# Block maxima of a sparse attention: groups of four heads, and four slots in every step

**Trace summary.** One profiled execution on the slowest core, in us unless ns is written; L12 is line 12 of the kernel. 1 busy time (PEld: TensorE's weight loads), 2 busy tenths in 40 slices (PEclk: granted clock), 3 DMA queues, 4 the chain that ended last, 5 costly groups with the idle time before them and its releaser, 6 DMA issues.

```text
span 1063.4 us, 31141 instructions
## 1 busy us (share of the span) xinstructions
PE 841.4 (79%) x11038; PEld 593.4 (56%) x11039; DVE 653.9 (61%) x1468; ACT 452.0 (43%) x787; POOL 323.5 (30%) x313
## 2 busy tenths in 40 slices
PE   2998676888887888788887676785299679999992
PEld 1564332555554454445555465674189558888881
DVE  5662576767675767667671267674856436666662
ACT  1331201554544354545557434443144235555551
POOL 5100000010101010100101226445277706677766
PEclk9999895999998999989999867765599979999997
DMA  5648600122131212131300299222243275566752
GB/s 159 202 149 198 218 2 2 28 56 50 42 69 42 45 41 68 38 72 33 76 3 4 79 300 255 79 99 70 96 166 118 104 251 93 99 107 115 116 93 25
DMA packets 106119, 102.68 MB, mean 97 GB/s; under 512 B 12403, under 2 KB 95552, under 8 KB 105872
## 3 DMA queue, kind: packets, MB, share of 16 engines
q1 hardware_dynamic: 90384, 83.65, 28.0%
q0 software_dynamic: 15616, 17.36, 9.1%
HBM read 46.93 MB, written 47.06 MB: 88 GB/s over the span
## 4 chain that ended last, share of the span: by engine, by line
PE 60%; DVE 16%; issue 8%; SPq 6%; DMA 4%; POOL 3%; ACT 2%; DVEq 0%; ACTq 0%; POOLq 0%
PE banks L1446 14%; PE banks L1238 9%; DVE mx L726 8%; PE banks L1459 7%; PE banks L1191 5%; PE banks L1161 4%; SPq L607 3%; PE banks L1192 3%; PE banks L1426 2%; PE banks L1187 2%; PE banks L1213 2%; SPq L551 2%; PE banks L1211 2%; DMA q_stack<-mT 2%; PE banks L1167 2%
## 5 line engine op out<-in xcount | busy, mean ns | idle before, releaser
L726 DVE TENSOR_REDUCE mx<-banks 128x1 f32<-128x320 f32 (+2 forms) x576 | 278.7, 524 | 102.4 <-PE banks L1192 56.9
L1031 ACT ACTIVATE probs<-banks 128x640 f32<-128x640 f32 (+1 forms) x288 | 207.3, 773 | 222.8 <-PE banks L1219 159.0
L1446 PE MATMUL banks<-xT,w_hi 128*128 128x256 f16 x896 | 160.8, 278 | 3.0 <-DVE xT L987 1.0
L1238 PE MATMUL banks<-probs,v 128*32 128x128 f32 (+2 forms) x3840 | 132.7, 274 | 3.9 <-issue 3.0
L1446 PE MATMUL banks<-xT,w_lo 128*128 128x256 f16 x448 | 124.4, 278 | 0.0
L386 POOL DMA_DIRECT2D q_stack<-mT x32 | 17.4, 550 | 344.7 <-DVE mT L742 344.5
L1191 PE MATMUL banks<-k_stack,q_stack 128*64 128x128 f16 x768 | 87.9, 242 | 31.8 <-DVE mx L726 28.6
L1238 PEld LDWEIGHTS banks<-probs,v 128*32 128x32 f32 x3840 | 90.9, 111 | 34.1 <-issue 9.8
L1446 PEld LDWEIGHTS banks<-xT,w_hi 128*128 (+1 forms) x896 | 89.2, 100 | 17.1 <-issue 4.7
L1101 ACT CAST xT<-banks 128x512 f16<-128x512 f32 x56 | 32.8, 586 | 135.7 <-PE banks L1426 135.7
L1191 PEld LDWEIGHTS banks<-k_stack,q_stack 128*64 128x64 f16 x768 | 42.0, 108 | 85.3 <-DVE mx L726 50.7
(11 more groups left out here) (185 smaller groups left out, 1510.4 us busy)
## 6 DMA issues: line engine op xcount, KB each, us to landing
slots<-blank SPq DMA_DIRECT2D x10, 1060.0 KB, 15.7
w_raw<-in_w_all SPq DMA_DIRECT2D x9, 768.0 KB, 5.7
k_stack<-qk_parts SPq DMA_DIRECT2D x96, 64.0 KB, 2.2
q_stack<-qk_parts SPq DMA_DIRECT2D x96, 64.0 KB, 2.2
blk_rows<-slots SPq DMA_DIRECT2D x20, 265.0 KB, 3.1
w_raw<-slots SPq DMA_DIRECT2D x20, 265.0 KB, 3.2
v_rows<-v_out SPq DMA_DIRECT2D x16, 272.0 KB, 4.0
v<-v_rows SPq DMA_DIRECT2D x8, 544.0 KB, 4.4
```

What stands on the lines that cost most here:

```text
L726: nc.vector.tensor_reduce(mx[:, pair, col:col + 1], WORK[r][:, 0:width], AX.X, ALU.max).then_inc(work_used[r], 1)
L1031: nc.scalar.activation(probs[q % 3][:, 2 * p:2 * p + 2, 0:width], ST[p][:, :, 0:width], ACT.Exp, scale=SCALE).then_inc(exped[p], 1)
L1238: last = nc.tensor.matmul(PO[32 * k:32 * k + 32, bank, at:at + tokens.stop - tokens.start], V[hf][:, which, key_tile, h * VW:h * VW + 32], ...
L1446: last = nc.tensor.matmul(ps[:, base + r, GROUP * m:GROUP * m + GROUP], w[:, e, which, c, P * m:P * m + P], (x_lo if lo else x_hi)[r][:, c ...
```

**Starting point.**

- median of three runs: 1067.39 us
- profiled execution, own time: 1065.11 us
- its span: 1063.4 us
- mean granted clock of TensorE: 0.895
- TensorE busy: 841.4 us (79%)
- VectorE busy: 653.9 us (61%), of it the maxima (L726) 278.7 us in 576 reductions
- ScalarE busy: 452.0 us (43%)
- GpSimd busy: 323.5 us (30%)

**Computes.**

```python
x = x + attn(layernorm(x))        # block-sparse self-attention, 16 heads of 16, 4 batches of 1024 tokens
x = x + xattn(layernorm(x), ctx)  # one head, 77 keys
x = x + ffn(layernorm(x))         # 8 experts, top 2, and a shared one

def attn(h):                      # blocks of 64 tokens; qb, kb, vb: [b, head, 16, 64, 16]
    # block 0 and block 15: all keys; block 1: key blocks 0, 1, 2, 15; block 14: 0, 13, 14, 15
    # block l in 2..13: key blocks 0, l-1, l, l+1, 15
    aw = softmax(band)            # over all the keys of the block, scale 0.25
    ...
```

**Patch.** The maxima are handed over in two groups of four heads, each by its own negation, turn, copy and four DMAs of half the size. Every step holds four slots. 48 slots of the first unit are made in `first`, with its first group turned after 40; the steps 0 to 5 of a unit make the last 24 slots of the unit itself, the steps 6 to 17 the first 48 of the unit ahead. The second group of a unit is handed at step 6 (needed from step 9), the first group of the unit ahead at step 15. VectorE does the negation one step before the turn (in program order, before the slots of that step). In TensorE's program a slot follows each pair's scores and each half of the values, where two followed both pairs and the rest followed the values.

```diff
+GROUP_SLOTS = MAX_SLOTS // 2
+PER_STEP = MAX_SLOTS // UNIT_STEPS
+FIRST_SLOTS, TURN_FIRST = GROUP_SLOTS + 12, GROUP_SLOTS + 4
+OWN_STEPS = (MAX_SLOTS - FIRST_SLOTS) // PER_STEP
-OUT_AT = UNIT_STEPS - 2
-PRIOR_OUT_AT = 2
-SHIFT_AT = UNIT_STEPS - 3
-PER_STEP = [4 if q - PRIOR_OUT_AT in (0, 1) else 5 for q in range(SHIFT_AT)]
+PRIOR_OUT_AT, OUT_AT = 2, STEPS + 2
+SHIFT_AT = {0: UNIT_STEPS - 3, 1: OWN_STEPS}
...
-            mm = sb("mm", [P, P], f16)
-            mT = [sb(f"mT{i}", [P, P], f16) for i in range(2)]
+            mm = sb("mm", [P, 2, BLOCK], f16)
+            mT = [[sb(f"mT{i}_{g}", [BLOCK, P], f16) for g in range(2)] for i in range(2)]
...
+                shift_rows(b, hf, 1, before + work0_uses(ahead, "shift1"))
+                add_group(b, hf, 0, [before + work0_uses(ahead, "out0", j) for j in range(2)])
                 if ahead:
-                    shift_rows(*ahead)
-                add_group(b, hf, 0, [before + work0_uses(ahead, "out0", j) for j in range(2)])
+                    shift_rows(*ahead, 0, before + work0_uses(ahead, "shift0"))
...
             # VectorE, unit
-                for q in range(UNIT_STEPS + 1):
-                    if ahead:
-                        for i in range(TAKEN_BY[q], TAKEN_BY[q + 1]):
+                for q in range(UNIT_STEPS):
+                    if ahead or q < OWN_STEPS:
+                        for i in slots_of(q):
                             max_slot(uses, i)
+                    if q == OWN_STEPS - 1:
+                        negate(uses, b, hf, 1)
+                    if ahead and q == SHIFT_AT[0] - 1:
+                        negate(uses, *ahead, 0)
...
-                    if q == SHIFT_AT and ahead:
-                        shift(uses, *ahead)
+                    if q == SHIFT_AT[1]:
+                        keep_shift(uses, b, hf, 1)
+                    if q == SHIFT_AT[0] and ahead:
+                        keep_shift(uses, *ahead, 0)
...
             # TensorE, scores
+                if step == 0 and p == 0:
+                    pe.wait_ge(m_in[hf][g], 64 * (b + 1))
...
             # TensorE, first
-                for i in range(MAX_SLOTS):
+                for i in range(FIRST_SLOTS):
...
+                    if i == TURN_FIRST:
+                        shift(uses, 0, 0, 0)
                     max_slot(uses, i, 0)
...
             # TensorE, unit
-                pe.wait_ge(m_in[hf], 64 * (b + 1))
...
                     if q < UNIT_STEPS:
                         scores(b, hf, q, 0)
+                    more()
+                    if q < UNIT_STEPS:
                         scores(b, hf, q, 1)
-                    more(2)
+                    more()
                     ending = (b, hf, q - 1) if q else (*prior, UNIT_STEPS - 1) if prior else None
                     if ending:
                         for _ in values(*ending):
-                            pass
+                            more()
                     more(MAX_SLOTS)
```

More of the change, by code:

```diff
@@ L35 @@
 MAX_SLOTS = HH * STEPS
-R0_MAX, R1_MAX = MAX_SLOTS // 2, MAX_SLOTS // 2
-R0_FIRST, R0_ROUND = R0_MAX + 1, R0_MAX + 5
+GROUP_SLOTS = MAX_SLOTS // 2
+PER_STEP = MAX_SLOTS // UNIT_STEPS
+FIRST_SLOTS, TURN_FIRST = GROUP_SLOTS + 12, GROUP_SLOTS + 4
+OWN_STEPS = (MAX_SLOTS - FIRST_SLOTS) // PER_STEP
+R0_FIRST, R0_ROUND = FIRST_SLOTS // 2 + 1, MAX_SLOTS // 2 + 6
 R0_BEFORE = R0_FIRST - 2
-R1_ROUND = R1_MAX
+R1_FIRST, R1_ROUND = FIRST_SLOTS // 2, MAX_SLOTS // 2
 PAIRS = HH // 2
@@ L43 @@
 BOTH = ROWS + 2
-OUT_AT = UNIT_STEPS - 2
-PRIOR_OUT_AT = 2
-SHIFT_AT = UNIT_STEPS - 3
-PER_STEP = [4 if q - PRIOR_OUT_AT in (0, 1) else 5 for q in range(SHIFT_AT)]
-TAKEN_BY = [min(sum(PER_STEP[:q]), MAX_SLOTS) for q in range(UNIT_STEPS + 2)]
-assert TAKEN_BY[SHIFT_AT] == MAX_SLOTS
+PRIOR_OUT_AT, OUT_AT = 2, STEPS + 2
+SHIFT_AT = {0: UNIT_STEPS - 3, 1: OWN_STEPS}
 ALL_TILES = BATCH * TILES
@@ L69, in max_part, with slots_of @@
     return (pair, j // 2, j % 2, j % 2) if j < 4 else (pair, j - 2, None, j % 2)
+def slots_of(q):
+    return range(FIRST_SLOTS + PER_STEP * q - (MAX_SLOTS if q >= OWN_STEPS else 0), FIRST_SLOTS + PER_STEP * (q + 1) - (MAX_SLOTS if q >= OWN_STEPS else 0))
 def work0_uses(ahead, what, j=0):
     def maxima(step):
-        return -(-TAKEN_BY[step + 1] // 2) if ahead else 0
-    shift = int(bool(ahead))
-    return {"prior_out1": maxima(PRIOR_OUT_AT + j) + j + 1, "shift": R0_MAX + 3, "out0": maxima(OUT_AT + j) + shift + j + 3, "out1": j + 5}[what]
+        return PER_STEP // 2 * (step + 1 if ahead else min(step + 1, OWN_STEPS))
+    if what == "prior_out1":
+        return maxima(PRIOR_OUT_AT + j) + j + 1
+    if what == "shift1":
+        return maxima(SHIFT_AT[1]) + 3
+    if what == "out0":
+        return maxima(OUT_AT + j) + j + 4
+    if what == "shift0":
+        return maxima(SHIFT_AT[0]) + 6
+    return maxima(UNIT_STEPS) + j + 6
 def need(engine, sem, value):
@@ L223, in program @@
         qk_stored, v_stored = sems("qk_stored", 2), sems("v_stored", 2)
-        stack_in, v_in, m_in = [sems(f"stack_in{i}_", 2) for i in range(2)], sems("v_in", 2), sems("m_in", 2)
+        stack_in, v_in, m_in = [sems(f"stack_in{i}_", 2) for i in range(2)], sems("v_in", 2), [sems(f"m_in{i}_", 2) for i in range(2)]
         st_full, exped, pv_done = sems("st_full", 2), sems("exped", 2), sems("pv_done", 3)
@@ L377, in _, with shift_rows @@
                 rsqrt(b, 1)
-            def shift_rows(b, hf, first=None):
-                R = 2 * b + hf - 1
-                wait_apart(pool, work_used[0], R0_BEFORE + R0_ROUND * R + work0_uses(True, "shift") if first is None else R0_FIRST)
+            def shift_rows(b, hf, g, used):
+                wait_apart(pool, work_used[0], used)
                 for part in range(2):
@@ L385, in shift_rows @@
                         row = 64 * e + ROWS + part
-                        pool.dma_start(Qst[hf][row:row + 1, e, :, :].rearrange("o j (s q) -> o (j s) q", q=BLOCK),
-                                       mT[hf][64 * part:64 * part + 64, 64 * e:64 * e + 64]).then_inc(m_in[hf], 16)
+                        pool.dma_start(Qst[hf][row:row + 1, e, 2 * g:2 * g + 2, :].rearrange("o j (s q) -> o (j s) q", q=BLOCK),
+                                       mT[hf][g][32 * part:32 * part + 32, 64 * e:64 * e + 64]).then_inc(m_in[hf][g], 16)
             def add_group(b, hf, g, at):
@@ L398, in unit @@
                     add_group(*prior, 1, [before + work0_uses(ahead, "prior_out1", j) for j in range(2)])
+                shift_rows(b, hf, 1, before + work0_uses(ahead, "shift1"))
+                add_group(b, hf, 0, [before + work0_uses(ahead, "out0", j) for j in range(2)])
                 if ahead:
-                    shift_rows(*ahead)
-                add_group(b, hf, 0, [before + work0_uses(ahead, "out0", j) for j in range(2)])
-                if not ahead:
+                    shift_rows(*ahead, 0, before + work0_uses(ahead, "shift0"))
+                else:
                     add_group(b, hf, 1, [before + work0_uses(ahead, "out1", j) for j in range(2)])
-            rounds(pool, lambda: shift_rows(0, 0, first=True), unit)
+            rounds(pool, lambda: shift_rows(0, 0, 0, TURN_FIRST // 2 + 1), unit)
             def norm_scale(n, turn, var, mv, var_eps, rs, ready):
@@ L726, in max_slot, with negate, keep_shift @@
                 nc.vector.tensor_reduce(mx[:, pair, col:col + 1], WORK[r][:, 0:width], AX.X, ALU.max).then_inc(work_used[r], 1)
[L728 to L733, removed]
+            def negate(uses, b, hf, g):
+                n = 2 * (2 * b + hf) + g
+                of = mx[:, 2 * g:2 * g + 2, :]
+                for r in range(2):
+                    dve.wait_ge(work_used[r], uses.base[r] + uses.n[r])
+                nc.vector.tensor_tensor(of[:, :, 0:2], of[:, :, 0:2], of[:, :, BLOCKS_OF_64:BLOCKS_OF_64 + 2], ALU.max).then_inc(dve_step, 1)
                 dve.wait_ge(dve_step, 3 * n + 1)
-                hi, lo = (mm[:, 64 * k:64 * k + 64].rearrange("p (j s) -> p j s", s=BLOCKS_OF_64) for k in range(2))
-                nc.vector.tensor_scalar(hi, mx[:, :, 0:BLOCKS_OF_64], -1.0 / SHIFT, None, ALU.mult).then_inc(dve_step, 1)
+                hi, lo = (mm[:, g, 32 * k:32 * k + 32].rearrange("p (j s) -> p j s", s=BLOCKS_OF_64) for k in range(2))
+                nc.vector.tensor_scalar(hi, of[:, :, 0:BLOCKS_OF_64], -1.0 / SHIFT, None, ALU.mult).then_inc(dve_step, 1)
                 dve.wait_ge(dve_step, 3 * n + 2)
-                nc.vector.scalar_tensor_tensor(out=lo, in0=mx[:, :, 0:BLOCKS_OF_64], scalar=-1.0 / SHIFT, in1=hi,
+                nc.vector.scalar_tensor_tensor(out=lo, in0=of[:, :, 0:BLOCKS_OF_64], scalar=-1.0 / SHIFT, in1=hi,
                                                op0=ALU.mult, op1=ALU.subtract).then_inc(dve_step, 1)
+            def keep_shift(uses, b, hf, g):
                 dve.wait_ge(work_full[0], uses.next(0))
-                dve.wait_ge(m_in[hf], 64 * b)
```

(55 more changed lines are left out.)

**Predicted.** No engine was taken as full in attention: TensorE waits for VectorE in slot bursts and for handed rows. Terms -12.6, -4, -24.5, +6 and +2 gave -33 us, to 1034 us, between 1018 and 1054.

**After the run.** New time over old: 1.0118, so slower.

The changed kernel took 1079.22 us (median of four runs, 1075.34 to 1080.77), 1.0118 times the kernel before (1065.81 us beside it), with a 95% interval of 1.008 to 1.0157. The profiled execution took 1075.34 us, its span is 1073.3 us. It is slower where 33 us faster were forecast.

What follows compares the result with a forecast made beforehand.

Steps and rivals of the forecast that it cites:

- TensorE's work in a whole unit: Seven whole attention units: four slots of 0.23 us per step, 50.9 us a unit, 3.5 us saved each, -24.5 us.
- The prediction's own counter-case: Slot between values' halves stalls TensorE's queue, delays scores: 0.25 us more per step, 61 us a unit, about 1095; slower 0.05.
- The opening: Stretch before the first unit: 24 slots fewer at 0.53 us, -12.6 us; handover behind eight slots, -4 us.
- twice as many handovers: Attention stage: doubled handovers, with extra small VectorE operations in order, cost +2 us.
- The wait for the handed rows: Next unit's wait after three slotless steps, 17.8 us over eight units; its saving is counted within the whole units' -24.5 us.
- The last unit: Last attention unit gets 24 slots: six steps longer by 0.9 to 1.1 us each, +6 us.

**Why the prediction was wrong.**

The main cause of the slower kernel is the slot that the change puts between the two pairs' scores on TensorE. It cuts their run of like matmuls in two, as another slot cuts the values; the rest of the change, called the new schedule here, is the two groups, their two handovers and four slots in every step. With these scores put back together, and nothing else undone, the kernel took 1049.76 us instead of 1079.22, 0.985 of the kernel before. With the values put back in one piece and the scores still apart it took 1079.15 us, and with both put back 1052.26. The price depends on the schedule around the cuts: both cuts in the old schedule gave 1076.07 us, 1.0102 of the kernel before (1.002 to 1.0184), some 8 us, where they cost 27 us in the new one.

**The step that failed: TensorE's work in a whole unit.** The prediction took a slot at 0.23 us of TensorE wherever it stands, a unit at 44.62 us if TensorE never waits and 51.5 us if nothing overlaps, and chose 50.9 us between them, 24.5 us saved in seven units. TensorE's busy time in a unit grew from 44.95 to 50.89 us with the same matmuls, and even the three shortest units took 53.8 to 54.1 us, above both bounds. The price was in none of the rows that it summed, as they are totals of a unit, but it could be read in the chain: the second pair's scores took 0.14 us right behind the first pair's, which took 0.26. With a slot between, the second pair's took 0.26 too, and the values 0.93 us in two pieces where one took 0.80. The scores are matmuls of 50 rows by 64 columns, the values 128 by 32, the slots 128 by 64, so a slot in a run of either changes the shape twice, at 0.12 to 0.13 us for both changes. Two cuts in each of 18 steps are 4.7 us by that; the two orders within the new schedule differ by 5.65 (45.24 and 50.89), and the rest has no cause shown. The Trainium skill, "TensorEngine Tiling (Array Packing)", section "Tiling Modes", says that changing the tiling mode drains TensorE. This trace agrees, in that every cut costs time, 0.12 to 0.13 us for its two changes. That it is the drain, and not the lost overlap of one run with the next in some other way, was not taken apart by a run.

**What the time hangs on was not the work alone.** TensorE's work rises with each cut and the time does not follow it. With the cut in the values alone a unit took 50.5 us at 47.5 us of work, with no cut 50.9 us at 45.2, with the cut in the scores alone 55.0 us at 47.5. Two banks carry the slots, so in the uncut order TensorE waits for VectorE's reductions; a slot between the values' halves costs about what it takes off these waits (TensorE's idle time in a unit fell from 5.65 to 2.98 us). A slot between the scores puts the second pair's scores behind a bank wait that they used to fill, most of all after a turned output (TensorE turns a finished output into one of the two banks, and the next slot there waits until VectorE has read it): three steps of nine, two right behind turned outputs and one behind the turned maxima, were 0.39 us longer. That the bank wait makes this difference is read from the chain of waits, not shown by a run of its own. The prediction's own counter-case was a slot between the halves of the values; that slot proved harmless, and its 61 us a unit did not come. (Its total has an error too: seven units of 61 us instead of 50.9 add 71 us to the forecast of 1034, about 1105 us and not 1095.) The new schedule with TensorE's old order took 50.9 us in an undisturbed unit, the forecast figure. That is in part luck, as the 50.9 was a choice between two bounds, made for the new order.

**The opening** was forecast at 12.6 + 4 = 16.6 us less and came at 15.6 less. That step holds. The 2 us taken for twice as many handovers were not measured apart.

**The wait for the handed rows** was 17.8 us in eight waits by the view of who waited for these DMAs, and is 2.5 us in one, but not all of that came back. At two turns of the program's loop TensorE now stands still for 3.7 and 4.0 us with no releaser that the profile shows. The kernel before stood there too, 3.0 us put down to the DMA at the first turn and 4.3 us with no releaser at the second by the list of waits. These 7.3 us are two of the eight waits: the other six are 4.8 (in the opening), 1.9, 1.2, 0.9, 1.0 and 0.7 us, together 10.5. The prediction read all 17.8 us as a wait for the rows; 7.3 of them stayed (7.7 us now) though the rows come earlier. Of the kernel before and then of the kernel after, the waits of TensorE at the first of these turns (us in total, times, longest):

```profile
PE banks L1211 <- DMA q_stack<-mT: 3.0, 1, 3.0
```

```profile
PE banks L1235 <- issue: 3.7, 1, 3.7
```

The units after these turns ran at a granted clock of 0.92 and 0.88, so partly at the lower level of 1.2 GHz, and took 58.3 and 60.9 us; in the kernel before they had 0.92 and 0.93, and took 56.9 and 56.8 us. With the scores together the stall (4.0 us at the first turn) is there too; seven whole units took 371.3 us then, 14.8 less than before, where 24.5 were forecast. So the forecast would have been 9.7 us too large even with the uncut scores: it gave each of seven units the full gain of an undisturbed one.

**The last unit** was forecast 6 us longer and was 11.3 longer. Its first six steps took 18.3 us with four slots each, against 11.1 before, 1.2 us a step where 0.9 to 1.1 were taken. Then, three bare steps being only 5.7 us, TensorE waited 2.5 us for the second group's rows, and its last nine steps ran at a granted clock of 0.83 and took 19.9 us where they had taken 17.1 at 1.00. With the second group handed at step 4 instead of 6, and eight slots more in the opening, no wait was left, the last unit took 37.9 us and the kernel 1069.19 us, level with the kernel before (1.0011, 0.9975 to 1.0047), the scores still being cut. How much of the 7.4 us is the eight slots, the wait or the clock was not run apart; at 0.30 us a slot the slots are 2.4.

The remaining 3.0 us lie behind the attention, in code that the change does not touch. In the seven traces of this case the same code took from 461.4 us (the new order in the old schedule) to 474.2 us (the scores' cut alone), so 3.0 us can't be put down to the change. What moves it was not tried.

**What to carry to other kernels.**

Before spreading small matmuls evenly into a busy TensorE's gaps, look in the chain at what a group of like matmuls costs when it stands alone and when it follows its like; every cut is then a term of the sum, here 0.13 us, and a busy total of a unit does not show it. A cut is free only where it fills a wait that is there, and a slot that can wait for a bank must not stand ahead of work that fills that wait. A handover that is hidden in full units needs its own check in the shortest one, where the steps carry less.

**What the runs showed of the hardware.**

The same matmuls kept TensorE busy for 45.2, 47.5, 47.5 or 50.9 us in a unit by their order alone, all at a granted clock of 1.00. TensorE stood still at both turns of the loop (a body of two units, about 4,000 matmuls and weight loads) in every kernel, the longest wait there with no releaser in the profile being 3.0 to 4.3 us; in the kernel before, the 3.0 us at the first turn are put down to the DMA. What it is was not tried.
